# A projection stage written out step by step, its stores in blocks of four, and three groups of loads placed or cut differently

## The chip, the cores and the metric

The kernel runs on one core of one Trainium2 chip. That core has a matrix engine (PE in the rows, with its weight loads as PEld), a vector engine (DVE), a scalar engine (ACT), a general engine (POOL) and a queue engine (SP). SP only issues transfers, but ACT and POOL can issue them too. Each engine runs its own program in order, and engines wait for each other at semaphores. The metric is the device time of one execution, in microseconds (us); smaller is better.

## The reference

Two transformer layers over a batch of 16 sequences (`s`), 100 positions each (`b`), width 256, in float32:

1. Layer 0: cross attention into a context of 361 rows (only the 32 best scores of a query are kept), then a block of self attention across the 16 sequences, whose output is projected and added to a normalised copy of the hidden state: `h = y1 + attn @ proj.T`. The result is normalised, `z = (h - mean) * rsqrt(var + eps)`, scored against a router of 8 experts (`logits = (z * ln2w + ln2b) @ router`), and two experts of 1024 hidden units (GELU) are applied per token, with at most 500 tokens for an expert. Their weighted outputs are added to `x + h`.
2. Layer 1: layer norm, cross attention with a mask into the same context, residual, layer norm, a router with a hidden layer, and 4 experts, two per token. The output is the residual with the experts' outputs added.

## The kernel before, in words

The program is a row of blocks, each written for all engines by one function: `first_cross_attention`, `self_attention`, `project_and_score`, `route`, `expert_tiles`, `second_cross_attention`, `second_router`, then `route` and `expert_tiles` again, and `finish`. At the end of a block all engines meet, so a block begins only when every engine, SP included, has ended the one before.

Inside a block each engine gets a list of stages with offsets, such as `[(project, 3), (turn, 0), (logits, -1)]`. The helper `pipeline` runs through steps `n`, and in a step each stage works on batch `n + offset`; a batch is one of the 16 sequences (100 rows on the partitions). Steps at the edges are written out; the middle is a hardware loop over two steps. Buffers come in pairs (`b.u` is 0 or 1), so a stage that writes a buffer waits until the reader of two batches ago is done. Semaphores begin with a credit of 2 so that the looped waits hold from the first batch (`done` and `reuse` give the counts).

`project_and_score` (L723 to L875) does this for one batch. ACT copies the attended rows (`take`, L759) into `at`. PE multiplies them by `projT` (`project`, L855). DVE adds `Y1` to give `h` (L819), takes its statistics (L824, L830), and POOL makes `rs`, the power -0.5 of the variance (L799, L802). DVE then writes `z` (L836) into one of two buffers. PE transposes `z` (L863), ACT applies the norm's weight and bias (`turned`, L765), PE forms the logits (L871) and DVE copies them out (L841). POOL adds `h` to `X` (L807). SP stores `X` into the accumulator `acc0` (L778) and `z` into `z0` (L783), one batch (100 KB) at a time; both are in device memory, because the experts gather rows of `z0` and add their results to rows of `acc0` by index. The DVE stage that writes `z` is this:

```python
def norm(b):
    dve.wait_ge(g_rs, done(b.s))
    dve.wait_ge(st_z[b.u], b.loaded)
    dve.wait_ge(s_zT, reuse(b.s))
```

`expert_tiles` runs eight tiles, one per expert: SP loads 2 MB of weights for a tile two tiles ahead (L1183), POOL gathers the rows (L1213) and scatters the results (L1227), and the other three engines do the arithmetic.

`second_cross_attention` begins when the experts' last scatter has landed. SP first issues the residual `X` back from `acc0` in two parts, batches 0 to 1 and 2 to 15 (L1469), then `rW1` for the router after it (L1470, 512 KB), and then the context of the first batches, transposed (`ctxT`, L1476), its mask (L1480) and as rows (`ctxN`, L1484 and L1486). DVE takes statistics (L1576), normalises, PE transposes and forms the queries (L1655), ACT copies them (L1541), PE forms the scores against `ctxT` (L1664), and DVE applies the mask (L1595).

`finish` copies `acc1` to the output (L1798).

## Time and profile before

| | us |
|---|---|
| median of 3 runs | 998.41 |
| the runs | 998.22 to 999.17 |
| the profiled execution's own time | 995.15 |
| its span, first to last instruction | 993.3 |

| engine | busy us | share of the span |
|---|---|---|
| PE | 774.9 | 78% |
| DVE | 565.2 | 57% |
| ACT | 455.0 | 46% |
| POOL | 350.0 | 35% |

The profile follows one execution. Its span is 1.85 us shorter than its own time, and its own time is 3.26 us shorter than the median of the runs. The busy shares are means over all blocks; they don't say which engine a given block waits for. "Granted clock" is the rate that the chip grants PE: 1.00 is 2.4 GHz and 0.50 is 1.2 GHz.

### The profile page before, as it was taken

How to read it: one execution, taken by the hardware profiler on the slowest of the kernel's cores; microseconds unless marked ns; L12 is line 12 of the kernel's file. 1: busy time of each engine (PE TensorE's matmuls, PEld its weight loads, DVE VectorE, ACT ScalarE, POOL GpSimd, SP SyncE). 2: the span in 40 equal slices, each digit the busy share in tenths (PEclk: the TensorE clock that was granted, in tenths of full speed). 3: DMA queues.
4: the chain of work that ended last, by engine and by line, in shares of the span. 5: the costliest groups of instructions: out<-in, count | busy, mean ns of one | idle time of the engine just before them, and what ended most of it. 6: DMA issues, size and time to landing. Idle time of an engine off the chain costs nothing. (4 is left out here: it accounts for less than half of the span.)

```text
span 993.3 us, 18692 instructions
## 1 busy us (share of the span) xinstructions
PE 774.9 (78%) x5180; PEld 650.2 (65%) x5180; DVE 565.2 (57%) x1500; ACT 455.0 (46%) x1139; POOL 350.0 (35%) x463
## 2 busy tenths in 40 slices
PE   5899995498553339999999419997925999999990
PEld 4688884134332238999999417884724999999990
DVE  0599992496222734556665115662075788888870
ACT  1355552144111206656665104443303888888870
POOL 4244432252222043555534412330003354544431
PEclk9599997556555559999999859998955999999995
DMA  6233321900111114455512356771024577777723
GB/s 188 75 94 110 102 77 53 212 0 10 37 37 34 49 42 136 129 156 157 139 22 23 39 141 193 224 213 49 1 85 153 171 223 220 219 221 218 219 35 83
DMA packets 72180, 113.89 MB, mean 115 GB/s; under 512 B 24489, under 2 KB 60746, under 8 KB 69290
## 3 DMA queue, kind: packets, MB, share of 16 engines
q1 hardware_dynamic: 54774, 95.14, 30.4%
q0 software_dynamic: 15744, 16.62, 10.7%
q10 hardware_dynamic: 1620, 1.64, 0.6%
q8 instruction: 17, 0.28, 0.1%
q14 instruction: 25, 0.20, 0.1%
HBM read 96.63 MB, written 18.35 MB: 116 GB/s over the span
## 5 line engine op out<-in xcount | busy, mean ns | idle before, releaser
L1227 POOL DMA_INDIRECT acc<-f_ys,f_at_y x64 | 112.7, 1760 | 174.0 <-DVE f_ys L1335 74.6
L1313 DVE TENSOR_TENSOR f_h_lo<-f_g,f_h_hi 128x256 fp32r<-128x256 f32 (+1 forms) x192 | 97.7, 509 | 90.6 <-ACT f_h_hi L1272 87.7
L1292 DVE TENSOR_TENSOR w_lo<-raw,w_hi 128x512 fp32r<-128x512 f32 x192 | 130.8, 687 | 29.3 <-ACT w_hi L1252 24.4
L1398 PE MATMUL f_ps_y<-w_hi,f_h_hi 128*128 128x256 f32 (+1 forms) x512 | 145.2, 284 | 0.3
L1398 PE MATMUL f_ps_y<-w_lo,f_h_hi 128*128 128x256 f32 (+1 forms) x512 | 143.7, 281 | 0.0
L1398 PE MATMUL f_ps_y<-w_hi,f_h_lo 128*128 128x256 f32 (+1 forms) x512 | 143.6, 281 | 0.0
L1380 PE MATMUL f_ps_h<-f_x_hi,w_hi 128*128 128x256 f32 (+1 forms) x384 | 128.3, 334 | 12.2 <-ACT f_h_hi L1272 6.7
L1380 PE MATMUL f_ps_h<-f_x_lo,w_hi 128*128 128x256 f32 (+1 forms) x384 | 122.7, 319 | 0.0
L1380 PE MATMUL f_ps_h<-f_x_hi,w_lo 128*128 128x256 f32 (+1 forms) x384 | 122.5, 319 | 0.0
L1252 ACT CAST w_hi<-raw 128x512 fp32r<-128x512 f32 x176 | 111.0, 631 | 23.5 <-PE f_ps_y L1398 19.1
L1398 PEld LDWEIGHTS f_ps_y<-w_hi,f_h_hi 128*128 128x128 f32 (+1 forms) x512 | 96.0, 187 | 4.8 <-DVE f_h_lo L1313 1.7
L1398 PEld LDWEIGHTS f_ps_y<-w_lo,f_h_hi 128*128 128x128 f32 (+1 forms) x512 | 95.9, 187 | 2.3
L1398 PEld LDWEIGHTS f_ps_y<-w_hi,f_h_lo 128*128 128x128 f32 (+1 forms) x512 | 95.9, 187 | 0.0
L1380 PEld LDWEIGHTS f_ps_h<-f_x_hi,w_hi 128*128 128x128 f32 x384 | 73.8, 192 | 22.1 <-ACT f_h_hi L1272 13.3
L1213 POOL DMA_INDIRECT f_xs<-z,f_at_x x64 | 73.5, 1149 | 34.7 <-POOL f_at_x L1209 20.4
L1380 PEld LDWEIGHTS f_ps_h<-f_x_hi,w_lo 128*128 128x128 f32 x384 | 73.5, 192 | 5.0
L1380 PEld LDWEIGHTS f_ps_h<-f_x_lo,w_hi 128*128 128x128 f32 x384 | 73.9, 193 | 2.7
L1271 ACT ACTIVATE f_g<-f_ps_h,f_b 128x256 f32<-128x256 f32 x128 | 62.1, 485 | 19.0 <-PE f_ps_h L1380 12.4
L1271 ACT ACTIVATE f_g<-f_ps_h 128x500 f32<-128x500 f32 x64 | 37.8, 591 | 54.0 <-PE f_ps_h L1380 53.9
L1272 ACT ACTIVATE f_h_hi<-f_ps_h,f_b 128x256 fp32r<-128x256 f32 x128 | 61.4, 480 | 0.0
L1209 POOL COPY f_at_x<-fetch 128x2 int32 (+2 forms) x24 | 20.8, 868 | 73.2 <-PEq L1347 55.6
L765 ACT ACTIVATE zT_c<-psc_t,consts 128x100 f32<-128x100 f32 x32 | 12.1, 429 | 67.7 <-PE psc_t L863 67.7
(240 smaller groups left out, 1584.2 us busy)
## 6 DMA issues: line engine op xcount, KB each, us to landing
raw<-in_w_f SPq DMA_DIRECT2D x22, 2048.0 KB, 8.9
ctxT<-in_ctxT SPq DMA_DIRECT2D x16, 361.0 KB
e_ctxT<-in_ctxT SPq DMA_DIRECT2D x16, 361.0 KB, 4.2
ctxN<-in_ctx SPq DMA_DIRECT2D x16, 256.0 KB
raw<-in_w_f SPq DMA_DIRECT2D x8, 512.0 KB, 6.6
e_ctxN<-in_ctx SPq DMA_DIRECT2D x16, 256.0 KB
acc<-X SPq DMA_DIRECT2D x32, 100.0 KB
e_mask<-in_mask SPq DMA_DIRECT2D x16, 180.5 KB
```

The lines of the kernel that those rows point to most:

```text
L765: last = act.activation(zT[:, b.u, c, :], ps_t[b.u][:, c * B:(c + 1) * B], ACT.Identity, bias=keep.col("ln2b", c), scale=keep.col("ln2w", c))
L1209: pool.tensor_copy(at_x[:, b.u, :], keep.fetch[:, columns(b)]).then_inc(g_x, 1)
L1213: pool.indirect_dma_start(xs[0:size(m), b.u, m, :], None, rows_z, bass.IndirectOffsetOnAxis(ap=at_x[0:size(m), b.u, m:m + 1], axis=0), bou ...
L1227: pool.indirect_dma_start(acc, bass.IndirectOffsetOnAxis(ap=at_y[0:size(m), b.u, m:m + 1], axis=0), ys[0:size(m), b.u, m, :], None, bounds ...
L1252: act.copy(w_hi[:, b.u, c], raw[:, b.u, c]).then_inc(a_w, 1)
L1271: act.activation(g[:, f % 2, :], ps_h[f % 2][:, 0:N], ACT.Gelu, bias=bias)
L1272: act.activation(h_hi[:, f % RING, :], ps_h[f % 2][:, 0:N], ACT.Gelu, bias=bias).then_inc(a_g, 1)
L1292: dve.tensor_tensor(w_lo[:, b.u, c], raw[:, b.u, c], w_hi[:, b.u, c].bitcast(F32), ALU.subtract).then_inc(d_w, 1)
L1313: dve.tensor_tensor(h_lo[:, f % RING, :], g[:, f % 2, :], h_hi[:, f % RING, :].bitcast(F32), ALU.subtract).then_inc(d_h, 1)
L1380: mm = pe.matmul(ps_h[f % 2][:, 0:N], l, r, start=(k == 0), stop=(k == len(todo) - 1))
L1398: mm = pe.matmul(ps_y[b.u][0:size(m), m * D:(m + 1) * D], l, r, start=(f == 0 and k == 0 and m % 2 == 0), stop=(f == FC - 1 and k == 2), s ...
```

## The change

In `project_and_score` the loop goes: all 16 batches are written out for every engine by a new helper, `straight`, without credits. ACT's copy into `at` goes, and PE reads `AT` itself. `z` gets a buffer for all 16 batches, `Z`. It is written by ACT in place of DVE, as `h * rs + nb`, for which POOL now also makes `nm = -mean` and `nb = nm * rs`. The addition to `X` moves from POOL to DVE, between the statistics and their aggregation. SP stores four batches at a time (400 KB), four times for `X` and four times for `Z`. The logits of four batches gather in one PSUM bank and are copied out together.

In the first layer's `expert_tiles`, SP ends its program with the loads that the second cross attention needs for its batches 0 and 1 (`ctxT`, mask, `ctxN`) and with `rW1`; their tiles and semaphores now outlive the block. In `second_cross_attention` those loads are left out, and `X` is loaded on ACT's queue in five parts; DVE waits for each before the batch that needs it, and for the last two before batch 4. The first `expert_tiles` also no longer reserves three tiles that only the second uses.

In `finish` the copy is written as 64 rows of 25,600 bytes in place of 1,600 rows of 1,024.

```diff
+def straight(stages, count=S):
+    least, most = min(o for _, o in stages), max(o for _, o in stages)
+    for n in range(-most, count - least):
+        for stage, offset in stages:
+            if 0 <= n + offset < count:
+                stage(Batch(n + offset))
...
-        at = sb("at", [P, 2, QJ, B])
+        Z = sb("Z", [P, S, D])
...
+        rows = lambda t, s: t[0:TOKENS, :].rearrange("(s b) d -> b s d", b=B)[:, s:s + FOUR, :]
+        two_ago = lambda eng, what, b: eng.wait_ge(what, b.s - 1) if b.s >= 2 else None
-            def take(b):
-                act.wait_ge(s_h, reuse(b.s))
-                act.copy(at[:, b.u, :, :], AT[:, :, b.s, :]).then_inc(a_at, 1)
+            def norm(b):
+                act.wait_ge(d_h, b.s + 1)
+                act.wait_ge(g_rs, b.s + 1)
+                act.wait_ge(g_nb, b.s + 1)
+                act.activation(Z[0:B, b.s, :], h[0:B, b.u, :], ACT.Identity, bias=nb[0:B, b.u:b.u + 1],
+                               scale=rs[0:B, b.u:b.u + 1]).then_inc(a_z, 1)
...
-            pipeline(act, [(take, 4), (turned, 0)])
+            straight([(norm, 1), (turned, 0)])
         @block.sync
         def _(sp):
-            for x in st_z:
-                sp.sem_inc(x, 16)
-
-            def store_x(b):
-                sp.wait_ge(g_x, done(b.s))
-                sp.dma_start(keep.acc0[0:TOKENS, :].rearrange("(s b) d -> s b d", b=B)[b.s],
-                             X[0:B, b.s, :]).then_inc(st_x, 16)
-
-            def store_z(b):
-                sp.wait_ge(d_z, done(b.s))
-                sp.dma_start(keep.z0.rearrange("(s b) d -> s b d", b=B)[b.s],
-                             z[0:B, b.u, :]).then_inc(st_z[b.u], 16)
-
-            pipeline(sp, [(store_x, 2), (store_z, 0)])
-            sp.wait_ge(st_x, 16 * S)
-            for x in st_z:
-                sp.wait_ge(x, 16 * (S // 2) + 16)
+            for s in range(0, S, FOUR):
+                sp.wait_ge(d_x, s + FOUR)
+                sp.dma_start(rows(keep.acc0, s), X[0:B, s:s + FOUR, :]).then_inc(st_x, 16)
+                sp.wait_ge(a_z, s + FOUR)
+                sp.dma_start(rows(keep.z0, s), Z[0:B, s:s + FOUR, :]).then_inc(st_z, 16)
+            sp.wait_ge(st_x, 16 * S // FOUR)
+            sp.wait_ge(st_z, 16 * S // FOUR)
...
             def norm(b):
-                pool.wait_ge(d_mv, done(b.s))
-                pool.wait_ge(d_z, reuse(b.s))
-                pool.tensor_tensor(ve[0:B, b.u:b.u + 1], mv[0:B, b.u, 1:2], keep.view("eps")[0:B, :],
-                                   ALU.add).then_inc(g_ve, 1)
-                pool.wait_ge(g_ve, done(b.s))
-                pool.tensor_tensor(rs[0:B, b.u:b.u + 1], ve[0:B, b.u:b.u + 1], half[0:B, 0:1],
-                                   ALU.pow).then_inc(g_rs, 1)
-
-            def add(b):
-                pool.wait_ge(d_h, done(b.s))
-                pool.tensor_tensor(X[0:B, b.s, :], X[0:B, b.s, :], h[0:B, b.u, :], ALU.add).then_inc(g_x, 1)
-
-            pipeline(pool, [(norm, 2), (add, 2)])
+                pool.wait_ge(d_mv, b.s + 1)
+                two_ago(pool, a_z, b)
+                at = slice(b.u, b.u + 1)
+                pool.tensor_tensor(ve[0:B, at], mv[0:B, b.u, 1:2], keep.view("eps")[0:B, :], ALU.add).then_inc(g_ve, 1)
+                pool.tensor_tensor(nm[0:B, at], mv[0:B, b.u, 0:1], minus[0:B, :], ALU.mult).then_inc(g_nm, 1)
+                pool.wait_ge(g_ve, b.s + 1)
+                pool.tensor_tensor(rs[0:B, at], ve[0:B, at], half[0:B, 0:1], ALU.pow).then_inc(g_rs, 1)
+                pool.wait_ge(g_nm, b.s + 1)
+                pool.wait_ge(g_rs, b.s + 1)
+                pool.tensor_tensor(nb[0:B, at], nm[0:B, at], rs[0:B, at], ALU.mult).then_inc(g_nb, 1)
+
+            straight([(norm, 0)])
...
             def hidden(b):
-                dve.wait_ge(s_h, done(b.s))
-                dve.wait_ge(g_x, reuse(b.s))
+                dve.wait_ge(s_h, b.s + 1)
+                two_ago(dve, a_z, b)
                 dve.tensor_tensor(h[0:B, b.u, :], ps_h[b.u][0:B, 0:D], Y1[0:B, b.s, :], ALU.add).then_inc(d_h, 1)
 
             def stats(b):
-                dve.wait_ge(d_h, done(b.s))
-                carry(dve, passed)
+                dve.wait_ge(d_h, b.s + 1)
                 dve.bn_stats(st[0:B, b.u, :], h[0:B, b.u, :]).then_inc(d_st, 1)
 
+            def add(b):
+                dve.tensor_tensor(X[0:B, b.s, :], X[0:B, b.s, :], h[0:B, b.u, :], ALU.add).then_inc(d_x, 1)
+
             def aggregate(b):
-                dve.wait_ge(d_st, done(b.s))
-                dve.wait_ge(g_ve, reuse(b.s))
-                carry(dve, passed)
+                dve.wait_ge(d_st, b.s + 1)
+                two_ago(dve, g_ve, b)
+                two_ago(dve, g_nm, b)
                 dve.bn_aggr(mv[0:B, b.u, :], st[0:B, b.u, :]).then_inc(d_mv, 1)
 
-            def norm(b):
-                dve.wait_ge(g_rs, done(b.s))
-                dve.wait_ge(st_z[b.u], b.loaded)
-                dve.wait_ge(s_zT, reuse(b.s))
-                dve.tensor_scalar(z[0:B, b.u, :], h[0:B, b.u, :], mv[0:B, b.u, 0:1], rs[0:B, b.u:b.u + 1],
-                                  ALU.subtract, ALU.mult).then_inc(d_z, 1)
-
             def take_logits(b):
-                dve.wait_ge(s_l, done(b.s))
-                dve.tensor_copy(keep.LG[0:B, b.s, :], ps_l[b.u][0:B, 0:E0]).then_inc(d_l, 1)
-
-            pipeline(dve, [(hidden, 2), (norm, 1), (stats, 2), (take_logits, -2), (aggregate, 2)])
+                if b.s % FOUR < FOUR - 1:
+                    return
+                dve.wait_ge(s_l, b.s + 1)
+                dve.tensor_copy(keep.LG[0:B, b.s + 1 - FOUR:b.s + 1, :],
+                                ps_l[b.s // FOUR % 2][0:B, 0:FOUR * E0].rearrange("p (k e) -> p k e", e=E0)
+                                ).then_inc(d_l, 1)
+
+            straight([(hidden, 1), (stats, 1), (add, 1), (aggregate, 1), (take_logits, -3)])
...
             def project(b):
-                pe.wait_ge(a_at, done(b.s))
-                pe.wait_ge(d_h, reuse(b.s))
+                two_ago(pe, d_h, b)
                 for j in range(QJ):
-                    mm = pe.matmul(ps_h[b.u][0:B, 0:D], at[:, b.u, j, :], projT[:, j, :],
+                    mm = pe.matmul(ps_h[b.u][0:B, 0:D], AT[:, j, b.s, :], projT[:, j, :],
                                    start=(j == 0), stop=(j == QJ - 1))
                 mm.then_inc(s_h, 1)
 
             def turn(b):
-                pe.wait_ge(d_z, done(b.s))
-                pe.wait_ge(a_zT, reuse(b.s))
+                pe.wait_ge(a_z, b.s + 1)
+                two_ago(pe, a_zT, b)
                 for c in range(DC):
-                    mm = pe.transpose(ps_t[b.u][:, c * B:(c + 1) * B], z[0:B, b.u, c * P:(c + 1) * P],
+                    mm = pe.transpose(ps_t[b.u][:, c * B:(c + 1) * B], Z[0:B, b.s, c * P:(c + 1) * P],
                                       keep.ident[0:B, 0:B])
                 mm.then_inc(s_zT, 1)
 
             def logits(b):
-                pe.wait_ge(a_zT, done(b.s))
-                pe.wait_ge(d_l, reuse(b.s))
+                pe.wait_ge(a_zT, b.s + 1)
+                if b.s % FOUR == 0 and b.s >= 2 * FOUR:
+                    pe.wait_ge(d_l, b.s // FOUR - 1)
+                at = slice(b.s % FOUR * E0, (b.s % FOUR + 1) * E0)
                 for c in range(DC):
-                    mm = pe.matmul(ps_l[b.u][0:B, 0:E0], zT[:, b.u, c, :], router[:, c, :],
+                    mm = pe.matmul(ps_l[b.s // FOUR % 2][0:B, at], zT[:, b.u, c, :], router[:, c, :],
                                    start=(c == 0), stop=(c == DC - 1))
                 mm.then_inc(s_l, 1)
 
-            pipeline(pe, [(project, 3), (turn, 0), (logits, -1)])
+            straight([(project, 2), (turn, 0), (logits, -1)])
...
             pipeline(sp, [(load_w, 2)] + ([(load_b, 1)] if second else []), TILES)
+            if not second:
+                for s in range(2):
+                    sp.dma_start(keep.e_ctxT[:, s, :, :], io.ctxT[s]).then_inc(keep.ld_ct[s], 16)
+                    sp.dma_start(keep.e_mask[:, s, :], io.mask[s].to_broadcast([P, CTX])).then_inc(keep.ld_m[s], 16)
+                    sp.dma_start(keep.e_ctxN[:, s, 0:2, :],
+                                 io.ctx[s, 0:2 * P, :].rearrange("(c p) d -> p c d", p=P)).then_inc(keep.ld_cn[s], 16)
+                    sp.dma_start(keep.e_ctxN[0:CK[2], s, 2, :], io.ctx[s, 2 * P:CTX, :]).then_inc(keep.ld_cn[s], 16)
+                sp.dma_start(keep.rW1[:, :, :], io.w_e[:, :, 3 * D:3 * D + RH]).then_inc(keep.ld_rW1, 16)
...
+        PARTS = [slice(0, 1), slice(1, 2), slice(2, 4), slice(4, 8), slice(8, S)]
...
-            acc = keep.acc0[0:TOKENS, :].rearrange("(s b) d -> b s d", b=B)
-            for k, part in enumerate((slice(0, 2), slice(2, S))):
-                sp.dma_start(X[0:B, part, :], acc[:, part, :]).then_inc(ld_x[k], 16)
-            sp.dma_start(keep.rW1[:, :, :], io.w_e[:, :, 3 * D:3 * D + RH]).then_inc(keep.ld_rW1, 16)
...
             def load_T(b):
+                if not b.looped and b.s < 2:
+                    return
                 sp.wait_ge(s_sc, reuse(b.s))
                 sp.dma_start(ctxT[:, b.u, :, :], io.ctxT[b.s]).then_inc(ld_ct[b.u], 16)
...
+            acc = keep.acc0[0:TOKENS, :].rearrange("(s b) d -> b s d", b=B)
+            for k, part in enumerate(PARTS):
+                act.dma_start(X[0:B, part, :], acc[:, part, :]).then_inc(ld_x[k], 16)
...
-            dve.wait_ge(ld_x[0], 16)
-
             def stats_x2(b):
-                if not b.looped and b.s == 2:
-                    dve.wait_ge(ld_x[1], 16)
+                for k, part in enumerate(PARTS):
+                    if not b.looped and b.s == min(part.start, 4):
+                        dve.wait_ge(ld_x[k], 16)
                 dve.bn_stats(st[0:B, b.u, 0, :], X[0:B, b.s, :]).then_inc(d_st, 1)
...
-            sp.dma_start(io.out.rearrange("s b d -> (s b) d"), keep.acc1[0:TOKENS, :]).then_inc(stored, 16)
+            wide = lambda ap: ap.rearrange("(p k) d -> p (k d)", p=64)
+            sp.dma_start(wide(io.out.rearrange("s b d -> (s b) d")), wide(keep.acc1[0:TOKENS, :])).then_inc(stored, 16)
...
+        keep.rW1 = sb("rW1", [P, DC, RH])
+        keep.e_ctxT, keep.e_ctxN = sb("e_ctxT", [P, 2, DC, CTX]), sb("e_ctxN", [P, 2, 3, D])
+        keep.e_mask = sb("e_mask", [P, 2, CTX], I32)
+        keep.ld_ct, keep.ld_cn, keep.ld_m = ([ctx.enter_context(nc.semaphore(f"{n}{k}")) for k in range(2)]
+                                             for n in ("e_ld_ct", "e_ld_cn", "e_ld_m"))
```

## Rows read from the trace of the kernel before

**Rows 1.** Windows of four stretches: stretch, length; busy us of each engine; PEclk, DMA share, GB/s.

```profile
192.00:238.00 46.00, 44.81 (x399) 17.36 (x398) 39.98 (x154) 20.57 (x90) 20.02 (x19) 0.50 0.13 54
238.00:328.00 90.00, 46.64 (x160) 30.46 (x160) 23.65 (x80) 16.54 (x48) 22.86 (x48) 0.56 0.13 37
244.00:250.00 6.00, 3.68 (x18) 2.00 (x16) 2.80 (x8) 2.02 (x7) 2.97 (x7) 1.00 0.12 36
371.00:558.00 187.00, 185.90 (x1208) 170.31 (x1208) 103.22 (x151) 108.24 (x201) 88.20 (x65) 0.99 0.40 104
```

**Rows 2.** Tile `z_c`: its writer's durations and first, last start; what it waited for.

```profile
L836 DVE TENSOR_SCALAR z_c<-h,mv_c,rs_c x16: 410/412/807, 243.5 to 324.6; 100x256 f32<-100x256 f32 x16
...
  DMA z<-z_c: 54.5, 14
```

**Rows 3.** Timeline of the projection stage: start, us, engine, line, [idle before <-releaser].

```profile
242.60 0.19 POOL L799 TENSOR_TENSOR ve_c<-mv_c,consts 100x1 f32<-100x1 f32 x1 [12.99 <-DVE mv_c L830]
...
242.87 0.55 POOL L802 TENSOR_TENSOR rs_c<-ve_c,half 100x1 f32<-100x1 f32 x1
...
245.36 1.11 PE L855 MATMUL psc_h<-projT,at 128*100 128x256 f32 x4 [0.65 <-DVE h L819]
...
246.82 0.39 PE L863 MATMUL psc_t<-consts,z_c 100*128 100x100 f32 x2 [0.36 <-DVE z_c L836]
...
247.06 0.51 PE L871 MATMUL psc_l<-consts,zT_c 128*100 128x8 f32 x4
...
249.84 0.30 SPq L783 DMA_DIRECT2D z<-z_c  x1
252.00 0.41 DVE L836 TENSOR_SCALAR z_c<-h,mv_c,rs_c 100x256 f32<-100x256 f32 x1 [4.27 <-DMA z<-z_c]
...
258.56 0.78 PE L871 MATMUL psc_l<-consts,zT_c 128*100 128x8 f32 x4
...
259.32 2.03 PE L855 MATMUL psc_h<-projT,at 128*100 128x256 f32 x4
```

**Rows 4.** Groups by line: count, busy us, mean ns, idle before.

```profile
L819 DVE TENSOR_TENSOR h<-psc_h,Y 100x256 f32<-100x256 f32 x16 | 6.8, 424 | 7.6 <-PE psc_h L855 4.6 <-issue 2.4
L824 DVE BATCH_NORM_STATS2 st_c<-h 100x6 f32<-100x256 f32 x16 | 6.7, 419 | 0.1
...
L830 DVE BATCH_NORM_AGGREGATE mv_c<-st_c 100x2 f32<-100x6 f32 x16 | 2.9, 182 | 2.0 <-DVE st_c L824 0.7
...
L765 ACT ACTIVATE zT_c<-psc_t,consts 128x100 f32<-128x100 f32 x32 | 12.1, 429 | 67.7 <-PE psc_t L863 67.7
...
L281 ACT ACTIVATE sc<-ps_s,qb 100x361 f32<-100x361 f32 x16 | 9.0, 563 | 12.3 <-PE ps_s L500 12.3
```

**Rows 5.** Timeline, the stage's last stores and the next stage's first load.

```profile
322.48 2.90 SPq L783 DMA_DIRECT2D z<-z_c  x3
...
328.41 0.61 SPq L1054 DMA_DIRECT2D r_wqk<-in_w_e  x1
```

**Rows 6.** Timeline of the second cross attention's start.

```profile
577.57 0.78 SPq L1469 DMA_DIRECT2D X<-acc  x2
...
580.72 0.43 DVE L1576 BATCH_NORM_STATS2 e_st<-X 100x6 f32<-100x256 f32 x1 [21.25 <-DMA X<-acc]
...
586.01 0.33 ACT L1541 COPY e_qT<-e_ps_q 128x200 f32<-128x200 f32 x1 [2.12 <-PE e_ps_q L1655]
...
593.71 2.70 PE L1664 MATMUL e_ps_s<-e_ctxT,e_qT 128*100 128x361 f32 x4 [7.74 <-issue]
...
596.59 0.56 DVE L1595 COPY_PREDICATED e_sm<-e_mask,e_ps_s 100x361 f32<-100x361 int32 x1 [4.21 <-PE e_ps_s L1664]
```

**Rows 7.** DMA issues: count, KB each, median us to landing.

```profile
raw<-in_w_f SPq DMA_DIRECT2D x22, 2048.0 KB, 8.9
...
out<-acc SPq DMA_DIRECT2D x1, 1600.0 KB, 7.1
```

**Rows 8.** Timeline of SP in the experts: the tiles' weight loads.

```profile
372.79 115.66 SPq L1183 DMA_DIRECT2D raw<-in_w_f  x6
```

More of the change, by code:

```diff
@@ L791, in _ @@
+            sp.wait_ge(st_z, 16 * S // FOUR)
         @block.gpsimd
         def _(pool):
[L793 to L794 removed]
+            pool.memset(minus[:, :], -1.0).then_inc(g_minus, 1)
+            pool.wait_ge(g_minus, 1)
             def norm(b):
[L797 to L803 removed]
@@ L1136, in expert_tiles @@
         h_hi, h_lo = sb("h_hi", [P, RING, N], F32R), sb("h_lo", [P, RING, N], F32R)
-        yb = sb("yb", [P, SUB, D])
         ys = sb("ys", [P, 2, SUB, D])
-        b1, b2 = sb("b1", [P, 2, FC]), sb("b2", [P, 2, D])
+        if second:
+            yb = sb("yb", [P, SUB, D])
+            b1, b2 = sb("b1", [P, 2, FC]), sb("b2", [P, 2, D])
         ps_x = psum("ps_x", 1024)
@@ L1426, in second_cross_attention @@
         A, wvT = keep.A, keep.wvT
-        ctxT = sb("ctxT", [P, 2, DC, CTX])
-        ctxN = sb("ctxN", [P, 2, 3, D])
-        mask = sb("mask", [P, 2, CTX], I32)
+        ctxT, ctxN, mask = keep.e_ctxT, keep.e_ctxN, keep.e_mask
         sm = sb("sm", [P, 2, CTX])
@@ L1449, in second_cross_attention @@
         ps_s = [psum("ps_s0"), psum("ps_s1")]
-        ld_ct, ld_cn, ld_m, ld_x, st_z = ([sem(f"{n}{k}") for k in range(2)] for n in ("ld_ct", "ld_cn", "ld_m", "ld_x", "st_z"))
+        ld_ct, ld_cn, ld_m = keep.ld_ct, keep.ld_cn, keep.ld_m
+        st_z = [sem(f"st_z{k}") for k in range(2)]
+        PARTS = [slice(0, 1), slice(1, 2), slice(2, 4), slice(4, 8), slice(8, S)]
+        ld_x = [sem(f"ld_x{k}") for k in range(len(PARTS))]
         st_x = sem("st_x")
@@ L1478, in load_mask @@
             def load_mask(b):
+                if not b.looped and b.s < 2:
+                    return
                 sp.wait_ge(d_sm, reuse(b.s))
@@ L1482, in load_N @@
             def load_N(b):
+                if not b.looped and b.s < 2:
+                    return
                 sp.wait_ge(s_av, reuse(b.s))
@@ L1925, in two_layers @@
         keep.Y3T = sb("Y3T", [P, DC, S * B])
-        keep.rW1 = sb("rW1", [P, DC, RH])
         second_cross_attention(nc, io, keep)
```

28 lines of the change are left out of this document (11 added, 17 removed).

## The prediction

> **What bounds the kernel now.** I read the page's slices first, then windows by stage, then the waits and the timeline of two stages. In the experts PE is busy for 185.9 of 187 us at a granted clock of 0.99 [rows 1]; no part of the change takes work from PE there, so that stage stays as it is. In the projection stage, from 238 to 328 us, no engine is full: PE is busy 46.6 of 90 us by the page's generous count, at a mean clock of 0.56, and DVE 23.7 [rows 1]. The reader is to see there a loop that turns at the pace of a store. DVE writes `z` 16 times between 243.5 and 324.6 us, so one batch takes 81.1 / 15 = 5.4 us, and ahead of 14 of these writes it sat idle for the store of `z` two batches before, 54.5 us in all, 3.9 us each [rows 2]. One turn shows why: SP issues a store at 249.84, and DVE's next `z` starts at 252.00 [rows 3]. Two buffers, with stores of both `X` and `z` on one queue, can't cover that. Everything else in the stage waits for this `z`.
>
> The second cross attention starts in a similar way. SP issues the residual at 577.57 and `rW1` and the context behind it; the queries of batch 0 are copied at 586.01, but PE's scores start at 593.71 after 7.74 us in which no engine held them up [rows 6]. The only other semaphore before them is the load of `ctxT`. That wait is put down as "issue"; I read it as the transfer.
>
> **The projection stage after.** `Z` has a place for every batch, so no write waits for a store. What is late next? I go through the engines for one batch, with clock 1.00 durations where PE is concerned.
>
> PE: projection 1.11, two transposes 0.39, logits 0.51, together 2.01 us [rows 3].
> DVE: `h` 0.42, statistics 0.42, the aggregation 0.18 [rows 4], and the addition to `X` that comes from POOL. DVE has no such addition in this stage; the nearest row is `h`, same shape, 0.42. With an estimated 0.2 us for waits on its own results the sum is 1.65 us.
> POOL: two more operations like `ve` at 0.19. The start of `rs` follows that of `ve` by 0.27 and takes 0.55 [rows 3]. So 0.19 + 0.27 + 0.55 + about 0.25 = 1.25 us; the 100 x 256 addition leaves it.
> ACT: `take` goes, `norm` comes. No row shows 100 x 256 with scale and bias from tiles; 100 columns take 0.43 and 361 columns 0.56 [rows 4]. Between these I take 0.51. With two passes of `turned` that is 1.37 us.
>
> No engine exceeds 2.01, so I look at the loops. `h` still has two buffers, and is free when ACT has written `Z`: 0.42 + 0.42 + 0.42 + 0.18 + 0.2 on DVE, 1.25 on POOL, 0.51 on ACT and about 0.2 for hand-overs is 3.6 us, for two batches, 1.8 each. PE runs ahead by two: projection of batch b (1.11), the chain to `Z` (3.6), then the logits of the batch before, which wait until ACT, after `norm`, has done `turned` (0.96), then these logits (0.51), then the projection of b + 3: 6.2 us for three batches, 2.06 each. Both loops and PE meet near 2.0; I take 2.1 us a batch. The bounds are DVE's 1.65 and, for loops that don't mesh, 2.4.
>
> The first `ve` stands at 242.60 [rows 3]. ACT's copy no longer precedes it and DVE's addition does, about 0.4 each, so I leave it. Then POOL 1.25 and ACT 0.6 give `Z` of batch 0 at 244.4, and 15 x 2.1 later the last at 275.9. The stage can't end before SP's last store has landed. Before, the last issue ends at 322.48 + 2.90 = 325.38 and the next stage begins at 328.41, 3.0 us on [rows 5], for 100 KB. The last block is 400 KB. Two points give a slope: 100 KB took 2.16 us from issue to use (249.84 to 252.00) [rows 3] and 200 KB 3.15 (577.57 to 580.72) [rows 6], 1 us for each 100 KB, so 3 us more. PE's and ACT's last steps (transposes 0.39, `turned` 0.86, logits 0.51) fit under this store. 275.9 + 0.5 for the issue + 3.0 + 3.0 = 282.4, against 328.41: **46.0 us less**. If 400 KB land as fast as 100 KB the gain is 49; if the slope doubles, 43. The cover of the earlier blocks is gone for this one alone: it is the price of storing in blocks, and it is in the sum.
>
> **The loads moved into the experts.** SP issues the last tile's weights 115.66 us after 372.79, at about 488 [rows 8]; the added nine loads stand behind them: two `ctxT` and two pairs of `ctxN` at 361 KB each, two masks at 181 and `rW1` at 512, together 2.3 MB. Nothing else is queued behind them on SP in this block. At the pace of one tile's weights, 2 MB in 8.9 us [rows 7], they take about 10 us, inside the 70 us until PE ends at 558 [rows 1]. What shares the engines is POOL's gathers for the last tile and the scatters, each needed only a tile (115.66 / 5 = 23 us) later. Cost 0; if the cover failed, a gather late by at most these 10 us.
>
> In the second cross attention SP no longer stands in front. ACT issues five loads of `X`, at about 0.4 us each, and is not needed until PE has transposed the first batch, so the issues are hidden. The first part is 100 KB in place of 200, in front of a queue that also carries the rest; I keep 580.72 for its arrival, with 579.7 to 582.2 as bounds (one us per 100 KB less, half of the 3.15 more). So the queries stay at 586.01 to 586.34, and the scores follow at once, about 586.7 in place of 593.71: **7.0 us less**. The mask of batch 0 then starts near 589.6 and not at 596.59 [rows 6], with the same work behind. The parts of `X` for batches 8 to 15 must be there by batch 4's statistics, three steps on; 1.6 MB at 1 us per 100 KB from 577.6 would come at 593 to 594, about when that step begins, so at worst some 2 us are given back.
>
> **The last copy.** 1,600 KB land in 7.1 us; weights in rows of 16 KB move 2 MB in 8.9 [rows 7], which scaled to 1,600 KB is 7.0. The two row sizes cost the same, so I take 0, with 2 us either way.
>
> **Sum.** 995.15 - 46.0 - 7.0 - 0 = 942.2 for the profiled execution. It lies 3.26 us under the median of its runs, so I put the median at **945.2 us**. Own range: pace 1.65 to 2.4 gives -6.8 to +4.5, the last block -3 to +3, the start of the cross attention -1 to +2, the copy 2 either way. These rarely fall together: 937 to 953.
>
> **Rivals.**
>
> PE's clock stays at 1.20 GHz in the projection. Then PE's own sum is 2.03 + 0.78 [rows 3] and transposes of at most 2 x 0.39, 3.5 us, above every loop: 15 x 1.4 = 21 us back, 966. For it: with PE busy 44.8 of 46 us in the stage before, the clock was 0.50 throughout [rows 1]. Against it: between 244 and 250, when the same projections, transposes and logits came at 61% busy, it was 1.00, and it fell when PE stood still for the stores [rows 1, 3]. At half speed PE would have no idle time at all. The row of the stage before keeps this alive: 13%. The Trainium skill, TensorE: Matmul & The Clock Gate, Part 1: The HAM clock gate, says that the throttled state is the default and that activity releases it. By that rule PE, never idle at half speed, would leave it and the rival would get nothing; the 46 us at 0.50 don't agree with so simple a reading, so its chance stays.
>
> The chain of small steps becomes the bound. `Z` now passes PE, DVE, POOL (four operations), ACT and PE again, and each hand-over costs more than the bare durations. At 2.7 us a batch, 9 us are given back: 954. For it: the rows of `L830` already show 2.0 us of idle time in 16 [rows 4]. 13%.
>
> The early loads disturb the experts: a gather late by the 10 us that 2.3 MB take, less what is left of the tile, gives back up to the 7 us gained: 952. Against it is the 23 us of lead. 6%.
>
> On the other side, the last copy. 64 rows could fall on few of the 16 transfer engines. The weights' 2 MB in 8.9 us are 230 GB/s, 14.4 per engine [rows 7]; 1.6 MB take 57 us on two engines and 114 on one. With two it eats the whole gain (995), with one the kernel takes 1052. It decides from two engines down; 128 rows of 16 KB show nothing like it. 3%, of which 2 are for one engine and slower, and 1 for two, counted as no change. The Trainium skill, DMA: Bandwidth & Descriptors, section Why a DMA increments its semaphore by 16 and not by 1, gives a copy as many engines as divide its outer row counts, up to 16; 64 and 1,600 both give 16, and by that rule this rival falls away.
>
> **Chances.** Forecast 65%, clock 13, chain 13, experts 6, copy 3. The range 937 to 957 holds nearly all of the forecast, the chain and the experts: 8 in 10 with some loss at its edges. About 0.2% (2 us) is what a measurement can tell here: faster 0.97, within it 0.01, slower 0.02.
>
> **What would show it.** After: DVE or ACT in the projection with no wait on a store; the stage some 44 us long with a clock near 1.00; `Z` paced at 2.1 us; a last store of about 5 us with idle engines; the scores of the second cross attention under 1 us behind the queries; PE as busy in the experts as before; a last copy of about 7 us. I am wrong if the clock stays at 0.50 (pace 3.5), if ACT waits for `nb` so long that the pace is 2.7, or if PE shows waits for gathers in the last two tiles.

## The result

The changed kernel takes 933.09 us (median of 4 runs, 930.18 to 934.39) where the kernel before took 998.32 beside it: ratio 0.9349, interval 0.9317 to 0.9381. The forecast was 945.2 with a range of 937 to 957; the gain is 65 us and not 53. Measured a second time, both kernels unchanged, they gave 935.67 and 998.72, ratio 0.9371 (0.932 to 0.9421).

The profiled execution took 930.18 us, 2.9 under the median (before's lay 3.3 under its own); its span is 928.4. Its stages, each from its first instruction to the next stage's first (the projection from its first matmul, the second experts from the first load of their weights, which `route` issues):

| stage | before | after | after, second time | forecast of the difference |
|---|---|---|---|---|
| first cross attention, self attention | 239.1 | 235.8 | 238.8 | 0 |
| projection | 89.3 | 37.7 | 37.7 | -46.0 |
| route, first experts | 249.2 | 249.3 | 249.1 | 0 |
| second cross attention | 108.6 | 100.0 | 99.9 | -7.0 |
| second router, route | 51.7 | 51.7 | 51.7 | 0 |
| second experts | 247.5 | 245.5 | 245.7 | 0 |
| copy to the output | 7.9 | 8.4 | 7.6 | 0 |

So the two edited stages gave 60.2 us, 7.2 more than forecast, and 5.3 came from two stages whose code is the same.

Windows of the kernel after, called "after" from here on (columns as in [rows 1]): the projection stage, a part of it, and the stretch of the first experts in which the early loads run.

```profile
235.80:273.40 37.60, 30.68 (x160) 21.41 (x160) 20.71 (x68) 20.04 (x48) 16.36 (x65) 0.86 0.31 88
248.00:268.00 20.00, 17.73 (x104) 12.30 (x102) 12.94 (x44) 13.95 (x35) 11.23 (x44) 0.97 0.38 107
...
433.00:443.00 10.00, 10.00 (x69) 9.24 (x67) 4.88 (x9) 5.86 (x12) 3.58 (x4) 1.00 0.90 301
```

Against [rows 1], the same 160 matmuls now fit in 37.6 us at a clock of 0.86, and once the loop runs at 0.97. In the third window the DMA engines carry the early loads as well, at a busy share of 0.90, and PE is busy for all 10 us.

The tile `Z` of after, the answer to [rows 2]: its writer with the first and last start, its stores, and what the writer waited for.

```profile
L774 ACT ACTIVATE Z<-h,nb_c,rs_c x16: 599/600/602, 240.6 to 267.4; 100x256 f32<-100x256 f32 x16
L793 SPq DMA_DIRECT2D z<-Z x4: 282/293/596, 246.2 to 268.0; - x4
its engine sat idle before it (us, times) until:
  POOL nb_c L812: 14.5, 16
```

No store stands among the waits, and 15 steps take 26.8 us, 1.79 each in place of 5.4. ACT's operation takes 0.60.

One batch of after in the timeline (as [rows 3]), from its projection to its `Z`, and what PE does before the projection three batches on:

```profile
256.52 1.09 PE L853 MATMUL psc_h<-projT,AT 128*100 128x256 f32 x4
...
257.64 0.42 DVE L821 TENSOR_TENSOR h<-psc_h,Y 100x256 f32<-100x256 f32 x1 [0.44 <-PE psc_h L853]
...
258.10 0.43 DVE L825 BATCH_NORM_STATS2 st_c<-h 100x6 f32<-100x256 f32 x1
...
258.77 0.17 DVE L834 BATCH_NORM_AGGREGATE mv_c<-st_c 100x2 f32<-100x6 f32 x1
...
259.30 0.55 POOL L809 TENSOR_TENSOR rs_c<-ve_c,half 100x1 f32<-100x1 f32 x1
...
260.30 0.60 ACT L774 ACTIVATE Z<-h,nb_c,rs_c 100x256 f32<-100x256 f32 x1 [0.49 <-POOL nb_c L812]
...
260.81 0.74 ACT L781 ACTIVATE zT_c<-psc_t,consts 128x100 f32<-128x100 f32 x2
...
261.16 0.34 PE L861 MATMUL psc_t<-consts,Z 100*128 100x100 f32 x2
...
261.60 0.52 PE L871 MATMUL psc_l<-consts,zT_c 128*100 128x8 f32 x4
...
261.98 0.44 PE L853 MATMUL psc_h<-projT,AT 128*100 128x256 f32 x1
```

From one projection to the projection three batches on are 5.46 us here (3 x 1.79 = 5.37 in the mean): 1.12 to `h`, 3.26 to the end of `Z`, 0.70 until ACT's `zT` lets the logits start, 0.38 until the next projection. The records overlap: the logits are given 0.52, and the projection behind them starts 0.38 after their start.

The last stores and the next stage's first load (as [rows 5]), and the start of the second cross attention (as [rows 6]):

```profile
268.02 0.28 SPq L793 DMA_DIRECT2D z<-Z  x1
273.45 0.61 SPq L1054 DMA_DIRECT2D r_wqk<-in_w_e  x1
...
522.72 2.03 ACTq L1546 DMA_DIRECT2D X<-acc  x5
524.87 0.43 DVE L1590 BATCH_NORM_STATS2 e_st<-X 100x6 f32<-100x256 f32 x1 [20.29 <-DMA X<-acc]
...
530.16 0.33 ACT L1556 COPY e_qT<-e_ps_q 128x200 f32<-128x200 f32 x1 [2.12 <-PE e_ps_q L1669]
...
530.53 2.72 PE L1678 MATMUL e_ps_s<-e_ctxT,e_qT 128*100 128x361 f32 x4 [0.41 <-ACT e_qT L1556]
...
533.44 0.56 DVE L1609 COPY_PREDICATED e_sm<-e_mask,e_ps_s 100x361 f32<-100x361 int32 x1 [3.63 <-PE e_ps_s L1678]
```

Counted from the first issue of `X`: statistics at 2.15 us (3.15 before), scores at 7.81 (16.14), first mask at 10.72 (19.02). The scores now wait for the queries.

The clock plays a part in this stage that the forecast had nothing for. The same code of before took 108.6 us in the first profile, 110.7 in the second (`rep_before` below) and 111.8 to 112.4 in four other kernels that keep it. Up to the first mask these executions agree within 1.3 us; behind it the granted clock rises at different times. From 20 to 24 us after the first issue of `X`, first in before, then in `rep_before`:

```profile
597.60:601.60 4.00, 3.21 (x21) 2.29 (x21) 1.92 (x7) 2.81 (x7) 1.14 (x3) 1.00 0.83 236
```

```profile
598.50:602.50 4.00, 3.58 (x11) 2.44 (x11) 1.25 (x5) 2.23 (x4) 0.74 (x2) 0.50 0.80 226
```

In after it is at 1.00 from 12 us on, both times. So the gain of this stage is 8.6 us in the first pair of profiles and 10.8 in the second.

### The profile page after: what moved, and what is told of

Read it like the earlier page. It is cut to its first block and busy times, and to the rows that moved or that the text cites. A ratio compares the mean times of both kernels' runs of the same rounds, so it can differ in the third digit from the quotient of the medians.

```text
span 928.4 us, 18328 instructions
## 1 busy us (share of the span) xinstructions
PE 751.2 (81%) x5180; PEld 636.3 (69%) x5180; DVE 562.3 (61%) x1488; ACT 458.2 (49%) x1139; POOL 342.8 (37%) x480
## 5 line engine op out<-in xcount | busy, mean ns | idle before, releaser
L1218 POOL COPY f_at_x<-fetch 128x2 int32 (+2 forms) x24 | 21.2, 882 | 71.9 <-PEq L1356 55.1
L641 POOL TENSOR_TENSOR Ks<-K,consts 128x512 f32<-128x512 f32 x25 | 26.3, 1058 | 40.6 <-PE psb_s L707 31.4
```

The source lines that it names most:

```text
L641: pool.tensor_tensor(Ks[:, b.u, :, :, :], K[:, bass.ds(4 * b.s, 4), :].unsqueeze(2).to_broadcast([P, 4, G, T]), keep.kmask.unsqueeze(1).un ...
L1218: pool.tensor_copy(at_x[:, b.u, :], keep.fetch[:, columns(b)]).then_inc(g_x, 1)
```

## The experiments

**The whole kernels again, and each half alone.** `rep_before` and `rep_after` are the two kernels as they are. `proj_only` is the kernel before with the new `project_and_score`; `loads_only` is the changed kernel with the old one.

> The kernel before, once more, unchanged. Theory (the clock's phase): the first cross attention, whose code the change does not touch, ended 2.8 us earlier in the profile after than in the one before, because the granted clock rose at about 21 us in one and at about 47 us in the other; then this second profile of the same program may end that block up to 3 us away from the first, and the second experts up to 2 us. Rival (the change does it, by where tiles or instructions now lie): both profiles of the kernel before agree within 0.5 us in these two blocks. Ratio 1.00 in either case.

> The changed kernel, once more, unchanged. Both theories: ratio 0.933 to 0.937. Clock's phase: the blocks that the change does not touch differ from the first profile of this kernel by up to 3 us, while the projection (first projection to the route's first instruction, 37.7 us) and the start of the second cross attention (first load to first mask, 10.7 us) repeat within 0.5 us. Rival: everything repeats within 0.5 us.

> The kernel before with the projection stage of the changed kernel and nothing else. My account of the two traces gives this part 52 us: about 946 us, ratio 0.948. If the prediction's terms were right (46 us) it is 952, ratio 0.954. If untouched blocks gain by the change too, the sum of this run's gain and that of the run with the loads alone falls short of 65 us.

> The changed kernel with the projection stage of the kernel before: the early loads, the residual in parts and the last copy are left. Account of the traces: 8.3 us at the start of the second cross attention, some 0.4 us at its second mask, and 0.6 us lost in the last copy, 8 us in all: about 990 us, ratio 0.992. Prediction's terms: 7 us, 991. Rival (the loads disturb the experts): under 5 us gained, with PE waiting in the experts' last two tiles.

| | us | ratio to before | projection | second cross attention |
|---|---|---|---|---|
| rep_before | 999.56 | 1.0005 (0.9987 to 1.0022) | 88.7 | 110.7 |
| rep_after | 935.67 | 0.9371 (0.932 to 0.9421) | 37.7 | 99.9 |
| proj_only | 946.64 | 0.9463 (0.9431 to 0.9496) | 37.7 | 111.8 |
| loads_only | 992.19 | 0.9914 (0.9885 to 0.9943) | 89.1 | 102.4 |

By the ratios the projection gives 5.4% and the loads 0.9%, together 6.2% against 6.3% measured with both; by the plain medians it is 52.1 and 6.5 us against 63.1. The intervals are 0.3 to 0.5% wide to either side, so this shows no disturbance between the halves and can't exclude one of a few us. The stages are sharper: the projection takes 37.7 us with the loads and without, and the first mask of the second cross attention comes 10.7 to 10.8 us after the first issue in both kernels with the loads. The 102.4 of `loads_only`, against 99.9 for the same code, go with the clock: from 12 to 16 us it is 0.50 there and 1.00 in after. Up to the projection the two profiles of before differ by 1.5 us (239.1 and 240.7); their second experts both take 247.5.

**The projection, piece by piece.** `unroll` only writes the loop out. `keep16` also gives `z` 16 places, so that `z` waits neither for its store nor for the transposes of two batches before. `keep16_add` also moves the addition to `X` to DVE.

```diff
 unroll, for every engine of the stage:
-            pipeline(dve, [(hidden, 2), (norm, 1), (stats, 2), ...
+            straight([(hidden, 2), (norm, 1), (stats, 2), ...
 keep16, also:
-        z = sb("z_c", [P, 2, D])
+        z = sb("z_c", [P, S, D])
-                dve.wait_ge(st_z[b.u], b.loaded)
-                dve.wait_ge(s_zT, reuse(b.s))
 keep16_add, also:
-                pool.tensor_tensor(X[0:B, b.s, :], X[0:B, b.s, :], h[0:B, b.u, :], ALU.add).then_inc(g_x, 1)
+                dve.tensor_tensor(X[0:B, b.s, :], X[0:B, b.s, :], h[0:B, b.u, :], ALU.add).then_inc(g_x, 1)
```

> The kernel before with all 16 batches of the projection stage written out; two buffers for z, its wait for the store and everything else stay. Theory (the stage turned at the pace of the stores): z stays at 5.4 us a batch, the stage at 87 to 90 us, the time within 0.3% of before. Rival (the hardware loop itself cost a good part of the 5.4): the stage falls by 10 us or more.

> The same written out loop, and z with a place for each of 16 batches and no wait for its store; ACT's copy, DVE's writing of z and the single stores stay as before. Theory: removing this wait alone gives nearly all of the stage's gain: z at 1.9 to 2.2 us a batch, the stage 38 to 43 us, 46 to 51 us less than before. Rival (taking work off DVE and the blocks matter as much): pace 2.7 or more and a stage above 50 us.

> The kernel written out with 16 places for z and no wait for its store, and also with the addition to X taken from POOL and put on DVE behind the aggregation; z stays on DVE. Theory (DVE's z took 0.80 us in place of 0.41 there because POOL's addition ran at the same time): z falls to 0.41, and the loop of z, statistics, aggregation, ve and rs turns in 2.0 to 2.15 us in place of 2.46, so the stage takes 39.5 to 42 us in place of 46.3. Rival (z takes 0.80 for another reason, its place in the buffer of 16): z stays 0.80 and, with the addition on DVE too, the pace is 2.4 to 2.6.

| | us | ratio to before | us per batch | projection stage |
|---|---|---|---|---|
| unroll | 991.22 | 0.993 (0.991 to 0.9949) | 4.95 | 82.4 |
| keep16 | 956.78 | 0.9583 (0.9556 to 0.9611) | 2.46 | 46.2 |
| keep16_add | 953.06 | 0.9546 (0.9507 to 0.9585) | 2.14 | 40.4 |
| changed kernel | 935.67 | 0.9371 | 1.79 | 37.7 |

(The changed kernel also has the loads; compare stages.) The writer of `z` in the three, one fence for each:

```profile
L846 DVE TENSOR_SCALAR z_c<-h,mv_c,rs_c x16: 411/413/807, 241.9 to 316.2; 100x256 f32<-100x256 f32 x16
...
  DMA z<-z_c: 51.5, 14
```

```profile
L844 DVE TENSOR_SCALAR z_c<-h,mv_c,rs_c x16: 802/804/808, 243.3 to 280.2; 100x256 f32<-100x256 f32 x16
```

```profile
L843 DVE TENSOR_SCALAR z_c<-h,mv_c,rs_c x16: 411/412/415, 246.1 to 278.2; 100x256 f32<-100x256 f32 x16
```

`unroll` still waits for stores, yet its stage gains 6 us and takes 82.4, where 87 to 90 were expected. A part of one turn of before, and then the whole turn of `unroll`:

```profile
304.33 0.72 POOL L807 TENSOR_TENSOR X<-X,h 100x256 f32 x1
...
305.25 0.29 SPq L778 DMA_DIRECT2D acc<-X  x1
305.79 0.29 SPq L783 DMA_DIRECT2D z<-z_c  x1
```

```profile
269.99 0.41 DVE L846 TENSOR_SCALAR z_c<-h,mv_c,rs_c 100x256 f32<-100x256 f32 x1 [3.61 <-DMA z<-z_c]
...
270.91 0.18 DVE L840 BATCH_NORM_AGGREGATE mv_c<-st_c 100x2 f32<-100x6 f32 x1
...
271.95 0.72 POOL L817 TENSOR_TENSOR X<-X,h 100x256 f32<-100x256 f32 x1
272.70 0.28 SPq L788 DMA_DIRECT2D acc<-X  x1
273.02 0.34 SPq L793 DMA_DIRECT2D z<-z_c  x1
275.03 0.41 DVE L846 TENSOR_SCALAR z_c<-h,mv_c,rs_c 100x256 f32<-100x256 f32 x1 [3.59 <-DMA z<-z_c]
```

In the hardware loop SP issues the store of `X` 0.92 us behind the start of POOL's addition and the store of `z` 0.54 behind that; written out it is 0.75 and 0.32. That is 0.39 of the 0.45 us that a batch gains. So the wait was not for the store's landing alone. The store of an old `z` stood on SP behind the store of a newer `X`, which needed POOL's addition and, before it, the statistics that come behind the last `z` on DVE: 3.0 us of work and 2.0 of store. `keep16` cuts this loop: the stage goes from 88.7 to 46.2, 42.4 of 51.0 us, the 6 of `unroll` among them. Its pace, 2.46, is slower than the 1.9 to 2.2 expected. Then DVE's own order binds: `z`, statistics, aggregation, POOL's `rs`, the next `z`. In it `z` takes 0.80 us in all 16 cases. `keep16`'s timeline shows why:

```profile
260.62 0.72 POOL L817 TENSOR_TENSOR X<-X,h 100x256 f32<-100x256 f32 x1
260.69 0.81 DVE L844 TENSOR_SCALAR z_c<-h,mv_c,rs_c 100x256 f32<-100x256 f32 x1 [0.58 <-POOL rs_c L812]
```

Both start when `rs` is there. With the addition on DVE `z` takes 0.41 again, in `keep16_add`, and the turn is 2.14. The Trainium skill, SBUF — State Buffer, Who interferes with whom, says that DVE and GpSimd (POOL in the rows) contend for one shared pair of ports; the 0.80 and 0.41 agree with it, though no run here shows the ports themselves. From 2.14 to 1.79 lie the other edits. Writing `Z` on ACT, which takes `z` out of DVE's loop, is the likeliest of them; they were not tried singly.

**What sets 1.79.** `h4` gives `h` and its statistics four buffers, `lead4` also gives PSUM four and lets PE project four batches ahead; `store1` stores single batches.

```diff
 h4:
-        h = sb("h", [P, 2, D])
+        h = sb("h", [P, 4, D])
 lead4, also:
-            straight([(project, 2), (turn, 0), (logits, -1)])
+            straight([(project, 4), (turn, 0), (logits, -1)])
 store1, from the changed kernel:
-            for s in range(0, S, FOUR):
+            for s in range(S):
```

> The changed kernel with four buffers in place of two for h and its statistics alone; its PSUM and PE's lead of two stay. If the loop through h's two buffers (3.35 us from h to the end of Z, for two batches) sets the 1.79 us a batch, the pace falls towards the 1.33 us of the kernel with four of everything, and the stage by 5 to 7 us. If PE's lead of two batches sets it, the pace stays within 0.05 of 1.79.

> The changed kernel with four buffers in place of two for h, its statistics and its PSUM, and PE projecting four batches ahead in place of two. If the loop through h's two buffers or through PE's lead of two sets the 1.79 us a batch, the pace falls towards PE's own work (0.887 busy of 1.79, 1.6 us) and the stage by 2.5 to 3 us. If the engines' own work sets it, the pace stays within 0.05 of 1.79.

> The changed kernel with its stores in the projection stage cut from blocks of four batches to single ones, 32 of 100 KB. Theory (the last block of 400 KB is a tail that nothing covers): pace stays 1.8, and the stretch from the last Z to the next stage falls from 5.4 to 3.5 or less, so 2 to 2.5 us less. Rival (the tail is a fixed cost of any store): within 0.5 us of the changed kernel. Third way (32 issues on one queue hold the loop up): pace over 1.9 and a longer stage.

The writers of `Z` in `h4` and in `lead4`:

```profile
L775 ACT ACTIVATE Z<-h,nb_c,rs_c x16: 599/600/601, 244.8 to 271.4; 100x256 f32<-100x256 f32 x16
```

```profile
L776 ACT ACTIVATE Z<-h,nb_c,rs_c x16: 593/596/608, 243.9 to 263.9; 100x256 f32<-100x256 f32 x16
```

`h4` (939.55 us, ratio 0.9386, 0.9354 to 0.9417): 1.77 us a batch, stage 37.5. `lead4` (930.6, 0.9322, 0.9298 to 0.9345): 1.33 us a batch, stage 30.3, 7.3 less than the changed kernel's, where 2.5 to 3 were expected. So neither `h`'s buffers alone nor the engines' own work set 1.79, but PE's lead of two batches (with the PSUM that a longer one needs); the projection of a batch waits for the turn and the logits of earlier ones, as walked through above. With a lead of four, PE is busy for 15.62 of the 16 us from 246 to 262, DVE for 14.76 and ACT for 14.67; which of them sets 1.33 was not tried. The records of a batch come to 1.87 on PE (1.09 + 0.34 + 0.44) and to 1.41 on DVE (0.40 + 0.43 + 0.41 + 0.17), both more than the 1.33 that a batch takes, so records of one engine overlap.

`store1` (934.82, 0.9368, 0.9348 to 0.9389) has the pace of the changed kernel and a stage of 35.6. Its last store and the next load:

```profile
272.48 0.28 SPq L793 DMA_DIRECT2D z<-Z  x1
275.82 0.61 SPq L1054 DMA_DIRECT2D r_wqk<-in_w_e  x1
```

100 KB take 3.34 us to the next stage, 400 KB 5.43 (268.02 to 273.45): 0.7 us for each 100 KB more. The block's tail costs 2 us of the stage; the times of the whole kernels are too wide to show it.

**The start of the second cross attention.** Four kernels from the changed one: `late_ctx` issues the context's first loads and `rW1` at the start of this stage again; `x_two` loads `X` in two parts; `early_sp` does that on SP, with the context's loads still in the experts; `warm` adds 75 matmuls behind the experts' last and 16 ahead of this stage's first, which nobody reads.

```diff
 x_two and early_sp:
-        PARTS = [slice(0, 1), slice(1, 2), slice(2, 4), slice(4, 8), slice(8, S)]
+        PARTS = [slice(0, 2), slice(2, S)]
 early_sp, also:
-                act.dma_start(X[0:B, part, :], acc[:, part, :]).then_inc(ld_x[k], 16)
+                sp.dma_start(X[0:B, part, :], acc[:, part, :]).then_inc(ld_x[k], 16)
 warm, in the first experts and in the second cross attention:
+                for k in range(75):
+                    pe.matmul(ps_h[1][:, 0:N], w_hi[:, 1, 0:P], x_hi[:, 1, 0, :], start=True, stop=True)
+            for k in range(16):
+                pe.matmul(ps_o[:, 0:D], keep.ident, A[:, 0, :], start=True, stop=True)
```

> The changed kernel with the context's first loads and rW1 back at the start of the second cross attention, on SP; the residual stays in five parts on ACT. Theory (the scores waited for ctxT, not for the residual): first statistics still 2.1 to 2.2 us after the first issue, queries at 7.4, but the scores again several us behind the queries and the first mask at 13 to 19 us in place of 10.7; 3 to 8 us slower than the changed kernel. Rival (cutting the residual and moving it to ACT's queue gave the gain): scores right behind the queries, within 1 us of the changed kernel.

> The changed kernel with the residual in two parts (batches 0 to 1, 2 to 15) in place of five, on the same queue. Theory (the first part's size is worth 1 us): first statistics 3.1 us after the issue in place of 2.15, and everything to the end of the stage 1 us later. Rival (what follows hides it, or the last parts were late): the stage within 0.3 us of the changed kernel's, or shorter.

> The changed kernel with the residual back on SP in its two old parts; the context's first loads and rW1 stay in the experts, so the residual has the queue to itself. Theory (the scores of batch 0 waited for ctxT behind the residual on one queue; either edit alone takes it out): scores within 0.5 us of the queries at 8.3 to 8.8 us after the first issue, then DVE waits for the second part of 1.4 MB before batch 2's statistics, so the first mask at 13.5 to 14 us, the stage 102.5 to 103.5 us. Rival (the move to ACT's queue is needed): scores or the first statistics later by more than 1 us than in the kernel with two parts on ACT.

> The changed kernel with 75 matmuls more behind the first experts and 16 at the start of the second cross attention, whose results nobody reads, so that PE is not idle for the 24 us before that stage's first transposes. Theory (the granted clock rises late in this stage because PE stood still before it, and that costs time): clock 1.00 from the stage's start on, the first mask 1.5 to 2.5 us earlier, the stage 2 to 4 us shorter. Rival (PE isn't what the first batches wait for, or the clock stays at 0.50 all the same): stage within 0.5 us.

Offsets from the first issue of `X`, us:

| | ratio to before | first statistics | first scores | first mask | second mask | stage |
|---|---|---|---|---|---|---|
| before | | 3.2 | 16.1 | 19.0 | 23.2 | 108.6 |
| early_sp | 0.9375 (0.9325 to 0.9425) | 3.4 | 9.0 | 14.3 | 17.9 | 104.4 |
| x_two | 0.9371 (0.9339 to 0.9402) | 3.0 | 8.7 | 13.7 | 17.5 | 103.1 |
| late_ctx | 0.9383 (0.9362 to 0.9405) | 2.2 | 7.9 | 10.6 | 19.9 | 102.4 |
| changed kernel | 0.9371 (0.932 to 0.9421) | 2.2 | 7.8 | 10.7 | 14.3 | 100.0 |
| warm | 0.9393 (0.9377 to 0.9408) | 2.1 | 12.1 | 13.7 | 17.3 | 103.0 |

DVE's rows, first of before, then of `x_two`, then of `late_ctx`:

```profile
591.59 0.43 DVE L1576 BATCH_NORM_STATS2 e_st<-X 100x6 f32<-100x256 f32 x1 [6.62 <-DMA X<-acc]
```

```profile
540.86 0.43 DVE L1590 BATCH_NORM_STATS2 e_st<-X 100x6 f32<-100x256 f32 x1 [5.63 <-DMA X<-acc]
```

```profile
546.43 0.57 DVE L1597 COPY_PREDICATED e_sm<-e_mask,e_ps_s 100x361 f32<-100x361 int32 x1 [6.92 <-DMA e_mask<-in_mask]
```

(The ratios can't tell these kernels apart; the offsets can.) The scores are free in all of them: either edit, the early loads (`early_sp`) or `X` on another queue (`late_ctx`), takes `ctxT` out from behind `X`. What the forecast didn't see stands in the first of these rows: DVE, in order, takes batch 2's statistics ahead of batch 0's mask, and they wait for the 1.4 MB part. In before that wait ends at 591.59, 2.1 us ahead of the scores (593.71 in [rows 6]), and so was covered. With the scores free and `X` in two parts it is what holds the mask (14.3, 13.7); five parts take it away too, 3 us and not the 1 expected. In `late_ctx` batch 1's mask is issued at 537.38 only, behind SP's waits, and DVE stands 6.92 us for it. So of the 8.3 us at the first mask, 4.7 come with the early loads, 0.6 with ACT's queue and 3.0 with the parts, when the edits are made in this order. With ACT's queue and the parts in place (`late_ctx`) the early loads add nothing at the first mask, and 5.6 us at the second.

`warm` doesn't decide what the late clock costs: its 16 matmuls stood in front of the transposes, and the queries came 4 us later.

**All together.** `best` is `lead4` with stores of 4, 4, 4, 2, 1 and 1 batches and with 84 and 8 unread matmuls.

> The kernel with PE's lead of four and four buffers, its stores in blocks of 4, 4, 4, 2, 1 and 1 batches, and 84 unread matmuls behind the first experts and 8 at the start of the second cross attention. Theory: the projection stage 28 to 28.6 us (30.4 less the 2 us that single stores gave), and with PE kept busy until the transposes come the first mask 2 to 2.8 us earlier than in the changed kernel (8 to 8.8 us after the first issue) and the stage 97.3 to 98.3 us in place of 100; ratio to before 0.925 to 0.932. Rival for the second part (the unread matmuls stand in front of the transposes, or the clock falls all the same): first mask no earlier than 10.5 us, ratio 0.930 to 0.934.

It takes 928.19 us, ratio 0.9299 (0.9269 to 0.9329): its runs, 925.15 to 929.47, lie below all eight of the changed kernel's (930.18 to 939.86), and its interval overlaps `lead4`'s. The projection stage is 29.4 us, 0.9 less than `lead4`'s where 2 were expected, and the second cross attention 99.5. PE at that stage's start, from the timeline, and two windows:

```profile
519.02 5.38 PE L1665 MATMUL e_ps_o<-A_e,consts 128*128 128x256 f32 x16 [1.91 <-issue]
524.24 0.34 PE L1670 MATMUL e_ps_q<-consts,e_y 100*128 100x100 f32 x2
```

```profile
515.90:517.90 2.00, 1.21 (x6) 0.67 (x4) 0.00 (x0) 0.00 (x0) 0.00 (x0) 1.00 0.00 0
...
519.90:521.90 2.00, 2.00 (x7) 1.56 (x6) 0.66 (x3) 0.00 (x0) 0.76 (x2) 0.50 0.51 164
```

After 1.91 us of standing still the clock is at 0.50 with PE fully busy, the unread matmuls take 5.4 us and delay the transposes. From the queries to the first mask it is 2.0 us and not 3.3, at full clock; but the queries come 0.8 later. The rival held: by an estimate from these two stretches (3.3 and 2.0) the late clock costs the changed kernel 1.3 us there, and this didn't win it back at the first mask (10.25 against 10.72).

## Why the prediction missed

The direction, the two places and their order of size were right; the gain was forecast 12 us too small. (The sum itself, 942.2 + 3.26, is 945.4 and not 945.2.)

- **Pace, 2.1: mis-sized, 4.7 us.** 15 x (2.1 - 1.79). The step that failed is "No engine exceeds 2.01" with "Both loops and PE meet near 2.0". PE's sum was made of records that overlap: with a lead of four a batch takes 1.33, below PE's 2.01 and below DVE's 1.65, which the range took as the lowest. The Trainium skill, Perfetto Trace Analysis, Identifying the Most-Contended Engine, warns against judging PE by its matmul busy time, because pipelined instructions look smaller in the trace; here the sum of the records made PE look fuller than it was. The mechanism was named rightly in the second loop, 6.2 us for three batches; it measures 5.37, because `Z` is done 3.26 us after `h` starts and not 3.6 (DVE's four steps take 1.30 and not 1.64, from 257.64 to 258.94), and hand-over and logits take 1.08 and not 1.47. The first loop, through `h`, gave 1.8 by chance: `h4` shows that it doesn't bind.
- **Last store, +3 us: mis-sized by 1.** 5.5 us from the end of the last `Z` to the next stage and not 6.5; 0.7 us for each 100 KB and not 1.
- **First `Z`:** forecast done 5.3 us after the first projection, 5.38 measured.
- **"SP's store of `z`, two buffers and one queue":** right that it goes. What was missed is that DVE's and POOL's work stood in the same loop, and that removing the wait alone would have left 2.46 us a batch because POOL's addition doubles `z`. Moving it to DVE, costed at nothing on the path, gives 5.8 us of stage while `z` is on DVE (`keep16` to `keep16_add`).
- **Second cross attention, -7.0: mis-sized, by 1.6 us in the first pair of profiles and 3.8 in the second.** `X` came 1.0 us earlier than the value kept, inside its bounds. The reading that `ctxT` alone holds the scores was right; the wait behind it, DVE's for the second part, was not in the text, and neither was the clock, which rises later in the stage of before. The fear that batches 8 to 15 come late did not come true: no such wait is in the rows of after.
- **Early loads, 0:** right, the first experts take 249.1 to 249.6 in the kernels with them and 249.2 to 249.6 in those without.
- **Copy, 0:** right within its 2 us either way: 7.6 to 9.0 us with 64 rows, 7.6 to 7.9 with 1,600, over all profiles.
- **Rivals:** the clock was 0.97 from 248 to 268, while the loop ran (that rival's own sum, 2.03 + 0.78 + 2 x 0.39, is 3.59 and not 3.5); the small steps did not reach 2.7; the experts were not disturbed.
- **The range.** By the terms alone, 5.6 in the projection and 1.6 in the cross attention, the time would have been 938.0, inside. The other 5 us came from stages that the change doesn't touch and the range had nothing for: 3.3 in the first cross attention and 2.0 in the second experts. They go with the granted clock (below). The 3.3 are luck of this execution. Of 17 profiles it is the shortest up to the projection (235.8; the others take 237.6 to 241.7) and the only one whose clock is 1.00 from 28 to 31 us; the others have 0.50 there. As for the 2.0, from 30 to 33 us into the second experts the clock is 1.00 in after, `rep_after`, `loads_only` and `store1`, which take 245.5 to 246.0 there, and 0.50 in the other 13, which take 246.6 to 247.6. Six of these 13 have the loads moved as well, so whether the change has a part in it stays open. In the second pair of profiles the gain is 51.0 in the projection, 10.8 in the second cross attention, 1.9 and 1.8 in the two stages that are not touched; there the terms alone, 5.0 and 3.8, give 936.4, just outside.

## What to carry to other kernels

When a wait in a loop goes, walk the whole turn in each engine's order. Here three loops lay behind each other: the stores' at 5.4 us (4.95 written out), DVE's and POOL's at 2.46 (2.14 with the addition moved) and PE's at 1.79, and each edit was worth only what the next loop left. PE's records can't be added up to a bound; what binds a pipeline of small steps is how far its first stage may run ahead. A wait that ends just before another one is invisible until the other is removed, so look at what each in-order engine would wait for next.
